# Attention's preparation by single column blocks, with the normalisation between them, and fewer transfers and waits at its end

### What does this kernel compute?

```python
x = x + _layernorm(_L0_ffn_ref(_layernorm(x)))        # experts
# _L1_attn_ref, on _layernorm(x): b = 2, s = 1024, d_model = 128, h = 16 heads of hd = 8
ct_q = x @ Wd_q_w + Wd_q_b
query = heads(ct_q @ Wu_q_w + Wu_q_b) + heads(_rope(ct_q @ Wq_r_w + Wq_r_b, cos, sin))
ct_kv = x @ Wd_kv_w + Wd_kv_b
key = heads(ct_kv @ Wu_k_w + Wu_k_b) + heads(_rope(x @ Wk_r_w + Wk_r_b, cos, sin))
value = heads(ct_kv @ Wu_v_w + Wu_v_b)
attn = softmax(jnp.einsum('bhqd,bhkd->bhqk', query, key) / scale, axis=-1)
out = jnp.einsum('bhqk,bhkd->bhqd', attn, value).transpose(0, 2, 1, 3).reshape(b, s, d_model)
x = x + _layernorm(out @ Wo_w + Wo_b)
```

### Which lines change?

In preparation, every block now goes through all its steps before the next one begins. The combination and norm of block 2 come after block 0 on DVE and ACT, those of block 3 after block 1. TensorE signals each of the three queries' and keys' products by itself, and DVE waits for each by itself. The buffer `rest` moves onto memory that held expert weights. Of the stacks only group 0 stays in preparation, and SP no longer waits there for the part stores of blocks 2 and 3; group 1 is stacked in the attention block, followed by that wait (on SP, and on POOL and ACT ahead of their first attention work).

```diff
@@ second_attention, TensorE
                     pe.wait_ge(loaded_c, 48)
...
+                    turn(0)
+                    turn(1)
+                    down(0)
+                    queries(0)
+                    n1.at_least(pe, "evac", 2)
+                    keys(0)
+                    down(1)
+                    values(0)
+                    queries(1)
+                    keys(1)
+                    values(1)
+                    pe.wait_ge(ct_ready, 2)
+                    turn(2)
+                    down(2)
+                    queries(2)
+                    keys(2)
+                    values(2)
+                    turn(3)
+                    down(3)
...
@@ ScalarE
-                    for j in (0, 1):
+                    for j in range(2):
                         n1.xnt_of(act, j, XNT)
-                    compressed(0)
-                    compressed(1)
+                        compressed(j)
                     for j in range(NJ):
-                        if j == 2:
-                            for k in (2, 3):
-                                n1.deviation_y(act, k)
-                            for k in (2, 3):
-                                n1.deviation_x(act, k)
-                            for k in (2, 3):
-                                n1.xnt_of(act, k, XNT)
-                                compressed(k)
...
+                        if j < 2:
+                            n1.deviation_y(act, j + 2)
+                            n1.deviation_x(act, j + 2)
+                            n1.xnt_of(act, j + 2, XNT)
+                            compressed(j + 2)
@@ VectorE
                     for j in range(NJ):
-                        if j == 2:
-                            normalised()
...
-                            dve.wait_ge(psum, j + 1)
+                            dve.wait_ge(psum, 3 * j + 1)
...
                         if j < 2:
                             rests(j)
+                            normalised(j + 2)
@@ SyncE, preparation
                         if j == 1:
                             sp.wait_ge(parts_out[0], 16 * 6)
                             sp.wait_ge(parts_out[1], 16 * 6)
-                            for g in range(2):
-                                sp.wait_ge(rows_set, 2 + g)
-                                stack(sp, g)
-                                stack_halves(sp, g)
-                    sp.wait_ge(parts_out[0], 16 * 12)
-                    sp.wait_ge(parts_out[1], 16 * 12)
+                            sp.wait_ge(rows_set, 2)
+                            stack(sp, 0)
+                            stack_halves(sp, 0)
@@ SyncE, attention (parts_landed(eng) is the wait for all stores)
             def _(sp):
+                stack(sp, 1)
+                stack_halves(sp, 1)
+                parts_landed(sp)
                 stack(sp, 2)
@@ GpSimd, attention
+                parts_landed(pool)
                 for n in range(2):
                     pool.memset(VG[:, n, :, :, :], 0.0).then_inc(zeroed, 1)
@@ ScalarE, attention
+                parts_landed(act)
                 for t, v, u, s in steps():
```

More of the change, by code:

```diff
@@ L142, in __init__ @@
         self.y_stored, self.gathered = ([sem("ex_%s%d" % (n, b)) for b in range(2)] for n in ("y_stored", "gathered"))
-        self.after = WE[:, :, :].rearrange("p e i -> p (e i)")[:, 0:self.PC * D].rearrange("p (c d) -> p c d", d=D)
+        weights = WE[:, :, :].rearrange("p e i -> p (e i)")
+        self.after = weights[:, 0:self.PC * D].rearrange("p (c d) -> p c d", d=D)
+        self.rest = weights[:, self.PC * D:self.PC * D + 2 * NB].rearrange("p (u n) -> p u n", u=2)
     def gather(self, pool, b, GY):
@@ L1397, in stack_halves, with parts_landed @@
                              ).then_inc(halved[g % 2], 16)
+        NS = 16
+        NM = sb("NM", [P, 2, NS])
+        MD, MP, MT = sb("MD", [P, NS]), sb("MP", [P, 2, 3, NS], BF16), sb("MT", [3 * NS, 2, P], BF16)
+        TS, RD = sb("TS", [P, 2, 4, 4, DH1 + 1]), sb("RD", [P, 2, 4, 4])
+        def parts_landed(eng):
+            for n in range(2):
+                eng.wait_ge(parts_out[n], 16 * 12)
         with ExitStack() as c:
@@ L1406, in second_attention @@
             r3 = sbi("r3", [P, NB])
-            qk, rest = sbi("qk", [P, 2, NB]), sbi("rest", [P, 2, NB])
+            qk, rest = sbi("qk", [P, 2, NB]), chosen.rest
             ct_psum, ct_ready, q_psum, k_psum, v_psum, q_read, k_read, v_read, dve_done = (
@@ L1448, in down, with turn, queries @@
                     def down(j):
+                        n1.at_least(pe, "evac", j + 1)
                         wait(pe, ct_ready, j)
                         pe.matmul(ps[:, 0, :], w("Wdown"), XNT[:, NB * j:NB * (j + 1)], start=True, stop=True).then_inc(ct_psum, 1)
-                    pe.wait_ge(loaded_c, 48)
-                    for j in (0, 1):
+                    def turn(j):
+                        if j > 2:
+                            pe.wait_ge(ct_ready, j)
                         n1.turn(pe, j)
[L1455 to L1459, removed]
-                        if j == 2:
[L1461 to L1465, removed]
+                    def queries(j):
                         pe.wait_ge(ct_ready, j + 1)
@@ L1468, in _, with keys, values @@
                         for n, name in ((2, "Wqr"), (3, "Wqr_sw"), (1, "Wuq")):
-                            ins = pe.matmul(ps[:, n, :], w(name), ct, start=True, stop=True)
-                        ins.then_inc(q_psum, 1)
+                            pe.matmul(ps[:, n, :], w(name), CT[:, j % 2, :], start=True, stop=True).then_inc(q_psum, 1)
+                    def keys(j):
                         wait(pe, k_read, j)
-                        pe.matmul(ps[:, 5, :], w("Wkr"), x, start=True, stop=True)
-                        pe.matmul(ps[:, 6, :], w("Wkr_sw"), x, start=True, stop=True)
-                        pe.matmul(ps[:, 4, :], w("Wuk"), ct, start=True, stop=True).then_inc(k_psum, 1)
+                        x = XNT[:, NB * j:NB * (j + 1)]
+                        pe.matmul(ps[:, 5, :], w("Wkr"), x, start=True, stop=True).then_inc(k_psum, 1)
+                        pe.matmul(ps[:, 6, :], w("Wkr_sw"), x, start=True, stop=True).then_inc(k_psum, 1)
+                        pe.matmul(ps[:, 4, :], w("Wuk"), CT[:, j % 2, :], start=True, stop=True).then_inc(k_psum, 1)
+                    def values(j):
                         wait(pe, v_read, 4 * j)
@@ L1479, in _ @@
                         ins.then_inc(v_psum, 1)
[L1480 to L1483, removed]
+                    pe.wait_ge(loaded_c, 48)
+                    turn(0)
[17 more added lines that the diff above has]
+                    down(3)
+                    queries(3)
+                    keys(3)
+                    values(3)
                 @block.scalar
@@ L1532, in _, with normalised @@
                     chain = Count(dve_done)
[L1534 to L1543, removed]
+                    def normalised(j):
+                        chosen.combine(dve, chain, j, chosen.after, Y, n1.y_stat)
+                        n1.factors_y(dve, j)
+                        n1.sum_x(dve, j)
+                        n1.factors_x(dve, j)
+                        n1.xn_by_vector(dve, j)
                     def rests(j):
@@ L1568, in _ @@
                                                                op0=ALU.add, op1=ALU.mult))
+                            dve.wait_ge(psum, 3 * j + 2)
                             n = chain.add(dve.scalar_tensor_tensor(out=r2[:, :], in0=ps[:, bank[2], :], scalar=w(bs[2]), in1=sin,
@@ L1571, in _ @@
                             dve.wait_ge(dve_done, n - 1)
+                            dve.wait_ge(psum, 3 * j + 3)
                             dve.scalar_tensor_tensor(out=r3[:, :], in0=ps[:, bank[0], :], scalar=w(bs[0]), in1=r1[:, :],
@@ L1603, in second_attention @@
         OU = XNT[:, 0:S].rearrange("p (u n) -> p u n", u=2)
[L1604 to L1607, removed]
         (s_ready, smax_done, ring_ready, ring_used, pv_done, ou_ready, mp_ready, rd_ready, att_ready) = (
```

### What did one profiled run look like?

The page is one execution under the profiler, slowest core; times in us unless marked ns, Lnnn a source line. Parts: engine busy times, 40 slices in busy tenths (PEclk is TensorE's granted clock), DMA queues, the critical chain, the costliest instruction groups (busy, mean ns, idle before and its releaser), DMA issues. The chain is left out here.

```text
span 940.1 us, 15903 instructions
## 1 busy us (share of the span) xinstructions
PE 765.7 (81%) x5742; PEld 365.4 (39%) x5759; DVE 595.1 (63%) x1206; ACT 517.7 (55%) x1137; POOL 170.6 (18%) x261
## 2 busy tenths in 40 slices
PE   2799999979844899987270599999999999999644
PEld 1456565644322677764130023232323232332421
DVE  4556566552456233466750979898989898992286
ACT  1634344424532444462230078888888788889564
POOL 3011222220017601407231000000001110000010
PEclk9999999999955899999585589999999999999958
DMA  9600000000021331202223100111010101000001
GB/s 314 182 1 1 1 1 1 1 1 1 0 84 46 124 93 41 65 27 78 86 83 104 49 30 8 47 41 61 27 74 24 76 25 63 2 2 2 1 0 45
DMA packets 32028, 44.99 MB, mean 48 GB/s; under 512 B 3488, under 2 KB 26656, under 8 KB 30032
## 3 DMA queue, kind: packets, MB, share of 16 engines
q1 hardware_dynamic: 29248, 37.75, 11.6%
q0 software_dynamic: 2560, 4.41, 1.7%
q10 hardware_dynamic: 144, 1.81, 0.5%
HBM read 31.43 MB, written 12.32 MB: 47 GB/s over the span
## 5 line engine op out<-in xcount | busy, mean ns | idle before, releaser
L1833 DVE TENSOR_REDUCE sa_NM<-ps 128x1 f32<-128x1024 f32 x256 | 301.0, 1217 | 62.2 <-PE ps L1716 60.0
L1796 ACT ACTIVATE sa_PR<-ps 128x512 f32<-128x512 f32 x512 | 270.2, 599 | 50.0 <-PE ps L1734 48.2
L1734 PE MATMUL ps<-sa_QS,sa_KS 75*32 75x512 bf16 x2048 | 158.8, 386 | 10.2 <-DMA sa_QS<-sa_MT 7.8
L1745 PE MATMUL ps<-sa_PR,sa_VG 128*32 128x512 f32 x1024 | 133.3, 596 | 0.3 <-ACT sa_PR L1796 0.2
L1715 PE MATMUL ps<-sa_KS,sa_QS 64*128 64x512 bf16 x256 | 94.3, 407 | 41.0 <-PEq L1414 27.7
L1716 PE MATMUL ps<-sa_KH,sa_QH 64*128 64x512 bf16 x256 | 94.3, 407 | 0.0
L1734 PEld LDWEIGHTS ps<-sa_QS,sa_KS 75*32 75x32 bf16 x2048 | 43.8, 94 | 111.9 <-ACT sa_PR L1796 61.5
L1715 PEld LDWEIGHTS ps<-sa_KS,sa_QS 64*128 64x128 bf16 x256 | 22.1, 93 | 135.9 <-issue 80.6
L1302 DVE TENSOR_TENSOR ex_h<-ex_sg,ps 128x352 f32<-128x352 f32 x46 | 23.8, 518 | 67.2 <-ACT ex_sg L1170 59.7
L342 PE MATMUL ps<-WA,ATT 128*128 128x128 f32 x48 | 15.6, 453 | 52.9 <-ACT ATT L298 31.5
L1667 POOL CAST sa_MP<-sa_NM 128x16 bf16<-128x16 f32 x16 | 3.1, 195 | 236.7 <-DVE sa_NM L1833 236.7
(11 more groups left out here) (289 smaller groups left out, 1291.6 us busy)
## 6 DMA issues: line engine op xcount, KB each, us to landing
sa_QS<-parts_q SPq DMA_DIRECT2D x24, 192.0 KB
sa_KS<-parts_k SPq DMA_DIRECT2D x24, 192.0 KB
sa_QH<-parts_q SPq DMA_DIRECT2D x16, 192.0 KB
sorted_x<-zeros SPq DMA_DIRECT2D x2, 1472.0 KB, 11.5
sorted_y<-ex_ys SPq DMA_DIRECT2D x46, 64.0 KB
WE<-pack_b SPq DMA_DIRECT2D x2, 1408.0 KB, 8.2
WC<-pack_c SPq DMA_DIRECT2D x1, 1924.5 KB, 7.3
WA<-pack_a ACTq DMA_DIRECT2D x1, 1766.0 KB, 7.1
```

Source lines behind the costliest of these rows:

```text
L1734: ins = pe.matmul(ps[32 * c:32 * (c + 1), bank(n), :], KS[0:KR, g % NQ, kc // 4, h, k:k + 32], QS[0:KR, g % NQ, u % 2, h, :], start=True, ...
L1745: ins = pe.matmul(ps[32 * h:32 * (h + 1), PV, :], VG[:, (u // 2) % 2, kc, h, :], PR[:, kc % 2, h, :], start=(kc == 0), stop=(kc == KC - 1) ...
L1796: act.activation(PR[:, kc % 2, h, :], ps[:, bank(n), :], ACT.Exp, scale=SCALE).then_inc(ring_used, 1)
L1833: dve.tensor_reduce(NM[:, v % 2, x:x + 1], ps[:, 2 * (t % 2):2 * (t % 2) + 2, :].rearrange("p b n -> p (b n)"), AX.X, ALU.max, negate=True ...
```

### How fast was the old version?

| | |
|---|---|
| time, median of 3 executions | 940.39 us (940.37 to 948.6) |
| profiled execution | 942.2 us, its span 940.1 us |
| mean granted TensorE clock | 0.905 |
| busy: PE, DVE, ACT, POOL | 765.7, 595.1, 517.7, 170.6 us |
| costliest group, row maxima (DVE, 256 of 1217 ns) | 301.0 us |
| exponentials (ACT, 512 of 599 ns) | 270.2 us |
| key scores (PE, 2048 of 386 ns) | 158.8 us |

### What happened to the run time?

Run time went down by 2.6%.

The changed kernel takes 918.42 us (median of 4 executions, 917.41 to 923.07); the kernel before took 942.84 us beside it (940.37 to 948.6). The ratio is 0.9742, with a 95% interval from 0.9705 to 0.9779. The profiled execution has a span of 916.4 us (940.1 before). Busy times hardly moved (PE 765.7 to 770.3 us, DVE 595.1 to 594.5, ACT 517.7 to 517.2), so no work was saved; what shrank is the time in which the engines stood idle.

The account below looks back on a forecast made before the run. The prediction took the sync queue, not an engine, to bound the kernel where the change acts. About 18 us from the queue and 6 to 7 from earlier arithmetic gave 940.4 - 25 + 1 = 916 us, range 909 to 926.

Parts of the forecast that it names:

- The queue's part: End of preparation: stores go out as their parts are ready with one group ahead, so attention starts about 18 us earlier.
- The interleaving: Preparation: block 1's parts come 9 to 10 us later, so the first stack is issued near 463.5 instead of 453.4.
- the strongest way to the other side: Attention waits for both groups, the queue starts and ends 10 us later: 950 us; slower by over 1% given 0.02.
- The earlier arithmetic: Preparation: block 2 no longer waits for block 3's norm, arithmetic ends near 486, another 6 to 7 us gained.
- the step that failed: Start of attention: stores go out as parts are ready, group 0 just landed, attention starts about 3 us after the arithmetic.
- One group's stack: Sync queue: two groups and all stores took at most 60 us before, so one group takes some 22.
- Group 1: In attention: needed 38 us in, near 528, and should land near 520 to 526.
- The small transfer of the maxima: In attention: together with group 1 it may cost 1 or 2 us.

### Why was the prediction right, and which of its terms were off?

The prediction was 916 us, within 909 to 926; 918.42 was measured. It named the sync engine's queue as what bounds this place: the part stores of blocks 2 and 3 stand behind the stacks of two groups (a group's stack is twelve transfers that bring its parts back into SBUF). **That is the main cause of the gain.** With only the queue's part of the change (group 1's stack and the wait for the stores moved out of preparation), attention started 18.0 us earlier in its profile, though the arithmetic ended as late as before (493.4 against 492.8 us), and the kernel took 926.9 us instead of 942.45. With the whole change but group 1's stack put back ahead of the stores, the kernel took 946.62 us and attention started 27.8 us later than with the change. With that stack behind the stores instead, it took 928.01 us.

Point by point (starts are counted from POOL's first memset in preparation, where two profiles are compared):

- *The queue's part was to remove about 18 us.* Right: 18.0 us by the run with that part alone. Inside it, the wait for the stores' landing is small: put back into the changed kernel it costs 4.4 us at attention's start.
- *The interleaving was to delay the first stack by 10 us, to 463.5.* It came at 460.15, 6.2 us later than before: one block's norm was sized at 9 us and took 8.0, and DVE's first work came 2.6 us earlier (5.70 instead of 8.29 us behind the first memset), which the sum left out. The direction matters: with the new order of work and the old queue, the kernel took 952.36 us, slower than the kernel before (ratio 1.0055 to 1.0122). This is the strongest way to the other side that the prediction gave (950 us, if the queue stays the limit and starts 10 us later). It did not come true in the change only because the other part shortens the queue.
- *The earlier arithmetic was to add 6 to 7 us.* Right in its sum, 7.5 us (72.63 us to attention's start with the queue's part alone, 65.10 with the whole change), but by two terms that were off and cancel, and that is luck. First, the arithmetic was forecast to end near 486, and ended at 481.5: the norms took 8.0 us instead of 9, and DVE began earlier. Second, and this is the step that failed, attention was to start 3 us behind the arithmetic because "with one group ahead of them the stores should go out as their parts are ready", with group 0's stack just landed. It started 489.35 - 481.5 = 7.8 us behind.
- *One group's stack was to take some 22 us in the queue.* This is the mis-sized term behind that step. The 22 was shared out of at most 60 us for two groups and all stores. One group alone took 28.6 us: with only the queue's part of the change its first issue was at 453.94, no store stood behind it, and the DMA engines fell idle near 482.5. In the changed kernel it took 29.2 us, from 460.15 to 489.35, where TensorE's wait ends with its landing. The stores stood behind it: three took 4.2 to 4.6 us to issue instead of 1.8 to 1.9. They alone would have held attention until about 489.1 (an estimate: SP's first issue in attention at 488.95, and 0.2 us, the step from there to the first matmul in two runs in which TensorE waited only for the end of preparation's block). So the two limits fell together, and both go back to group 0's stack. A further run agrees: with one signal for three products instead of separate ones that stack was issued 2.8 us later, the arithmetic ended 1.5 us later, and attention started 2.6 us later, again at the stack's landing. With the old order of work that stack had ended 2 us before the first of the stores was issued, at 484.65; the stores went out at once, and the gap was 3.5 us. By these times, arithmetic of the second half that ends still earlier would gain nothing in the changed kernel, unless the stack is issued earlier or takes less time; no run tried it.
- *Group 1 was to arrive in time, and 1 us to be lost in attention.* Right in size: no matmul waits for group 1's stacks, and the rest of the span grew by 1.3 us (427.05 against 425.78). Of that, 0.84 us had accrued by step 32, which came 39.10 us into attention instead of 38.26. The small transfer of the maxima, named as one that may cost it, did not: TensorE's waits for it sum to 7.2 us over attention, against 7.8 before.

These rows of the table by stretches, from the kernel with the queue's part alone, show the end of group 0's stack. The last two figures are the DMA engines' share and GB/s; before them stand the granted clock and, from the left, the stretch, its length and the busy time of PE, PEld, DVE, ACT and POOL.

```profile
479.00:482.50 3.50, 3.50 (x17) 2.21 (x17) 2.57 (x4) 1.68 (x3) 1.32 (x2) 1.00 0.13 53
482.75:484.50 1.75, 1.75 (x6) 0.79 (x5) 1.66 (x3) 0.97 (x4) 1.75 (x2) 1.00 0.00 0
```

The same table, for the kernel after and then the kernel before, shows where part of the loss inside attention lies: from 30 to 35 us into attention the granted clock was 0.62 instead of 0.79, so TensorE reached its full 2.4 GHz later in that stretch. Why it rose later is not shown.

```profile
519.40:524.40 5.00, 5.00 (x44) 1.26 (x40) 2.85 (x4) 2.78 (x6) 0.00 (x0) 0.62 0.19 59
```

```profile
544.30:549.30 5.00, 5.00 (x52) 1.35 (x44) 3.54 (x4) 3.55 (x7) 0.00 (x0) 0.79 0.00 0
```

Why one group's stack takes so long in the queue is read from the DMA share. While only stacks are in transfer, the sixteen DMA engines are busy for 0.19 of the time at 76 GB/s, as in the first row here, from the kernel with the new order of work and the old queue; while the stores run, with the stack ahead of them, the kernel after shows 0.47 and 170 GB/s in the second row.

```profile
465.70:485.70 20.00, 11.93 (x34) 5.85 (x34) 13.42 (x22) 7.46 (x18) 9.08 (x8) 0.80 0.19 76
```

```profile
481.50:489.35 7.85, 0.00 (x0) 0.03 (x1) 0.00 (x0) 0.00 (x0) 0.02 (x1) 0.50 0.47 170
```

The Trainium skill, page "DMA: Bandwidth & Descriptors", section "Rules for kernel authors", says that a transfer whose outermost dimension is a small number c, such as a leading broadcast of c copies, runs on at most c of the engines. The stack's query source has a leading broadcast of 3, and 3 of 16 engines would be a share of 0.19. The trace agrees with that number. It agrees a second time at the end of a stack, whose last two transfers have a leading dimension of 2: the share there is 0.13 at 53 GB/s, in the row from 479.00 to 482.50 above, and 2 of 16 would be 0.125. No run here changed the split of these transfers, so that the split is what makes the stacks slow is argued, not shown.

The same section of the Trainium skill advises issuing a transfer early and waiting late. Here that held for group 0 alone: group 1's stack, issued early and needed late, held back stores that were needed sooner, and attention started 27.8 us later for it.

### What carries over to other kernels?

A queue is a resource with an order: before moving a transfer early, look at what is issued behind it on the same engine, and when that is needed. Transfers that are needed last belong behind those that a stage's end needs; if the stage ends with a barrier, put them behind the barrier, since even their issues (twelve at about 0.7 us) delay it. And when an idle gap is bound by a queue, making the arithmetic ahead of it earlier brings nothing, or costs time if it delays the first transfer (952.36 us here, with the arithmetic 8 us earlier and the queue as before); free the queue first, then move the arithmetic. And time one transfer group by itself where a trace allows it, instead of sharing out a total: 22 us were put down for a group that takes 28.6.

### What was not expected of the hardware?

- The issue itself becomes slow when transfers are still outstanding: 0.7 us for each of the first transfers of the stacks, then 6.0 us for the fifteenth, and 4.2 to 4.6 us instead of 1.8 to 1.9 for three stores behind a single group that had not landed. The issuing engine stands meanwhile, so a block's end waits for it without any semaphore wait of the program.
- A short wait of TensorE inside attention could cost more than itself. With only group 1's stack and the wait for the stores moved out of preparation, TensorE waited 2.14 us for the maxima's transfer, and matmuls of 0.39 us took 0.60 to 0.65 us after it; the stretch's granted clock was 0.66. From attention's start to the issue of group 3's halves it then took 89.79 us, instead of 86.45 in the changed kernel, where the corresponding wait was 1.37 us and the clock stayed at its upper level. The two went together in these traces; that the wait caused the fall of the clock is not shown.
- A memset on POOL slows some of DVE's work: the four operations that finish block 2's norm took 1.12 us in the changed kernel, 2.96 us with the old queue and the new order of work, and 4.15 us with one signal for three products, where POOL's memset of 3.7 us overlapped them; in the kernel before, four scalings beside the same memset took 2.34 us instead of 0.84. Not all of it: in the changed kernel an operation that reads a product from PSUM took its usual 0.74 us under the same memset.
